# A new order of the steps on five engines, and other numbers of matmuls on zeros

**Profile.** One profiled execution on the slowest core, in us unless ns is written; L12 is line 12 of the kernel. 1 busy time (PEld: TensorE's weight loads), 2 busy tenths in 40 slices (PEclk: granted clock), 3 DMA queues, 4 the chain that ended last, 5 costly groups with the idle time before them and its releaser, 6 DMA issues.

```text
span 136.9 us, 3006 instructions; the slowest of 8 cores (133.3 to 136.9 us)
## 1 busy us (share of the span) xinstructions
PE 127.4 (93%) x1099; PEld 114.6 (84%) x1099; DVE 96.9 (71%) x258; ACT 63.8 (47%) x145; POOL 55.9 (41%) x78
## 2 busy tenths in 40 slices
PE   6999985798999959989999999999999999999991
PEld 4757864796999958979999989888889889999991
DVE  1678999975798789969688995863556427618762
ACT  0458946128878724781646293343133124323430
POOL 5336169702552293684542003183532333414400
PEclk9999999559999999999999999999999999999999
DMA  7689999860679992611300466040050120400202
GB/s 100 181 186 244 284 217 261 246 204 2 156 111 145 200 313 64 215 52 68 117 0 0 125 181 240 0 127 31 0 153 2 59 96 5 153 0 0 81 0 77
DMA packets 10307, 16.08 MB, mean 117 GB/s; under 512 B 1234, under 2 KB 6580, under 8 KB 10292
## 3 DMA queue, kind: packets, MB, share of 16 engines
q1 hardware_dynamic: 9716, 15.62, 41.9%
q10 hardware_dynamic: 576, 0.26, 1.9%
HBM read 15.32 MB, written 0.56 MB: 116 GB/s over the span
## 4 chain that ended last, share of the span: by engine, by line
PE 71%; DVE 13%; issue 4%; SPq 3%; DMA 3%; ACT 2%; POOL 1%; DVEq 0%; POOLq 0%
PE ffn_ps L933 15%; PE ffn_ps L934 13%; PE ffn_ps L935 13%; PE att_ps L933 8%; PE att_ps L935 8%; PE att_ps L934 8%; DMA k_block<-in_keys 3%; DVE w_lo L826 3%; PE att_ps L996 2%; SPq L406 1%; DVE stats L709 1%; DVE x_norm L775 1%; PE att_ps L983 1%; DVE resid L766 1%; PE att_ps L973 1%
## 5 line engine op out<-in xcount | busy, mean ns | idle before, releaser
L933 PE MATMUL ffn_ps<-x2t_hi,w_hi 128*128 128x256 f32 (+1 forms) x108 | 34.5, 319 | 2.9 <-DVE hidden L869 1.5
L934 PE MATMUL ffn_ps<-x2t_lo,w_hi 128*128 128x256 f32 (+1 forms) x108 | 33.3, 308 | 0.0
L935 PE MATMUL ffn_ps<-x2t_hi,w_lo 128*128 128x256 f32 (+1 forms) x108 | 33.2, 307 | 0.0
L933 PEld LDWEIGHTS ffn_ps<-x2t_hi,w_hi 128*128 128x128 f32 x108 | 21.4, 198 | 4.3 <-issue 2.0
L544 POOL TENSOR_TENSOR probs<-probs,spread 128x512 f32<-128x512 f32 x8 | 10.3, 1291 | 29.0 <-DVE probs L833 29.0
L935 PEld LDWEIGHTS ffn_ps<-x2t_hi,w_lo 128*128 128x128 f32 x108 | 21.4, 198 | 0.8
L934 PEld LDWEIGHTS ffn_ps<-x2t_lo,w_hi 128*128 128x128 f32 x108 | 21.5, 199 | 0.5
L551 POOL TENSOR_TENSOR w_lo<-raw,w_hi 128x256 fp32r<-128x256 f32 (+1 forms) x22 | 16.8, 782 | 10.9 <-ACT w_hi L644 10.9
L673 ACT ACTIVATE hidden<-ffn_ps 128x256 fp32r<-128x256 f32 (+2 forms) x28 | 11.3, 412 | 16.1 <-DVE ffn_ps L861 14.0
L544 POOL TENSOR_TENSOR act_one<-act_one,spread 128x256 f32<-128x256 f32 x15 | 11.6, 776 | 15.2 <-DVE act_one L833 12.8
L644 ACT ACTIVATE w_hi<-raw 128x768 fp32r<-128x768 f32 x21 | 17.4, 839 | 0.0
(11 more groups left out here) (131 smaller groups left out, 268.9 us busy)
## 6 DMA issues: line engine op xcount, KB each, us to landing
raw<-in_weights SPq DMA_DIRECT2D x21, 384.0 KB, 5.6
spread<-combine_rows SPq DMA_DIRECT2D x8, 512.0 KB, 4.2
v_raw<-in_values SPq DMA_DIRECT2D x4, 264.0 KB, 5.0
k_block<-in_keys SPq DMA_DIRECT2D x12, 64.0 KB, 4.3
resid<-in_x SPq DMA_DIRECT2D x4, 128.0 KB, 3.2
out<-resid SPq DMA_DIRECT2D x4, 128.0 KB, 1.8
k_block<-in_keys ACTq DMA_DIRECT2D x4, 64.0 KB, 4.4
raw<-in_last_gate_up SPq DMA_DIRECT2D x1, 128.0 KB, 6.3
```

Of the source, the lines that this page charges most:

```text
L933: nc.tensor.matmul(out_ap, a_hi, b_hi, start=first, stop=False, skip_group_check=True)
L934: nc.tensor.matmul(out_ap, a_hi, b_lo, start=False, stop=False, skip_group_check=True)
L935: return nc.tensor.matmul(out_ap, a_lo, b_hi, start=False, stop=last, skip_group_check=True)
```

**Old kernel.**

| what | value |
|---|---|
| time, median of 2 runs | 139.41 us (139.19 to 139.62) |
| the profiled execution's own time | 138.67 us |
| its span, slowest core (core 5) | 136.9 us; the cores lie between 133.3 and 136.9 us |
| busy, core 5 | TensorE 127.4, weight loads 114.6, VectorE 96.9, ScalarE 63.8, GpSimd 55.9 us |
| granted clock of core 5 at 20-25, 25-30, 30-35 us | 0.89, 0.50, 0.93; elsewhere 0.92 to 1.00 |
| the same of core 4 | 1.00, 1.00, 1.00 |
| granted clock of core 2 at 80-95 us | 0.92; from 0 to 80 and from 95 to 134 us 1.00 |
| four matmuls of route:0; two of queries:2, core 5 | 0.59 us; 0.38 us |
| one matmul of a down or gate_up step to the next, at 1.00 and at 0.50 | 0.12 and 0.21 us |
| one down step of one group at the end (six matmuls) | 0.7 us |
| gate_up:35 ends, down:35 starts, TensorE ends, core 5 | 128.4, 133.4, 134.1 us |
| last wait of a gate_up before it runs dense | 1.49 us at 51.40 us, for VectorE's lo step, which stands behind choose:2 |

**Computes.**

```python
# x: (64, 64, 256), ctx_2048: (64, 64, 256); per core 8 batches = 512 tokens = 4 pairs of batches
x = x + tanh(g_xattn[0]) * mha(layernorm(x), ctx_2048, ctx_2048)   # 16 heads of 16, causal, keys = values = ctx
h = layernorm(x)
x = x + tanh(g_ffn[0]) * ffn(h)
# ffn: 16 experts 256 -> 128 -> 256, and one shared part 256 -> 704 -> 256
probs = softmax(h @ w_router); w, ids = top_k(probs, 4); combine = one_hot(ids) @ (w / sum(w))
act = silu(einsum("th,ehf->tef", h, w_gate)) * einsum("th,ehf->tef", h, w_up)
moe = einsum("tef,efh->th", act * combine[:, :, None], w_down)
shared = (silu(h @ w_sh_gate) * (h @ w_sh_up)) @ w_sh_down
out = moe + sigmoid(h @ w_sh_expert_gate) * shared
```

**Patch.** The order of the steps is another on all five engines (TensorE, SyncE's transfers, GpSimd, ScalarE, VectorE); the steps themselves are the same. Of the zeros, score:0 has 7 instead of 5, turn0:0 4 instead of 8, turn1:1 6 instead of 5, value0:1 8 instead of 6, project:0 14 instead of 8, project:1 5 instead of 8: 55 zeros after steps instead of 51. LAST_OF keeps its value here. The diff is cut to TensorE, the first third of ScalarE, VectorE and the zeros.

```diff
@@ -44,7 +44,7 @@
 LAST_NARROW = JOINT + CHUNKS - NARROW
 FIRST_OF = (0, NARROW)
 GATED_FROM = (SHARED_CHUNKS, JOINT)
-LAST_OF = (LAST_NARROW - 1, TAIL)
+LAST_OF = (LAST_NARROW - 1 if NARROW < CHUNKS else NARROW - 1, TAIL)
...
 ORDER = {
     "PE":
         "queries:0 mask:0 score:0 queries:1 mask:1 score:1 turn0:0 turn1:0 value0:0 value1:0 turn1:1 turn0:1 "
-        "value1:1 value0:1 project:0 queries:2 route:0 project:1 gate_up:0 route:1 gate_up:1 weigh:0 "
-        "gate_up:2 weigh:1 mask:2 score:2 down:0 gate_up:3 gate_up:4 turn0:2 down:1 value0:2 turn1:2 "
-        "gate_up:5 queries:3 value1:2 gate_up:6 gate_up:7 down:2 project:2 down:3 route:2 gate_up:8 down:4 "
-        "gate_up:9 weigh:2 down:5 mask:3 score:3 gate_up:10 down:6 down:7 gate_up:11 turn1:3 turn0:3 value1:3 "
-        "value0:3 down:8 gate_up:12 down:9 down:10 project:3 gate_up:13 down:11 route:3 gate_up:14 gate_up:15 "
-        "down:12 gate_up:16 down:13 gate_up:17 weigh:3 down:14 gate_up:18 gate_up:19 gate_up:20 down:15 "
-        "down:16 down:17 gate_up:21 down:18 down:19 gate_up:22 down:20 gate_up:23 down:21 gate_up:24 down:22 "
-        "gate_up:25 down:23 down:24 gate_up:26 gate_up:27 down:25 gate_up:28 gate_up:29 gate_up:30 down:26 "
-        "down:27 gate_up:31 gate_up:32 gate_up:33 gate_up:34 gate_up:35 down:28 down:29 down:30 down:31 "
-        "down:32 down:33 down:34 down:35",
+        "value1:1 value0:1 project:0 project:1 route:0 queries:2 gate_up:0 route:1 gate_up:1 weigh:0 "
+        "gate_up:2 weigh:1 mask:2 score:2 down:0 gate_up:3 gate_up:4 down:1 turn0:2 turn1:2 value0:2 value1:2 "
+        "gate_up:5 gate_up:6 gate_up:7 down:2 project:2 down:3 queries:3 route:2 gate_up:8 down:4 gate_up:9 "
+        "weigh:2 down:5 mask:3 score:3 gate_up:10 down:6 down:7 gate_up:11 turn1:3 turn0:3 value1:3 value0:3 "
+        "gate_up:12 down:8 down:9 down:10 project:3 gate_up:13 route:3 down:11 gate_up:14 gate_up:15 down:12 "
+        "weigh:3 down:13 gate_up:16 down:14 gate_up:17 gate_up:18 down:15 gate_up:19 gate_up:20 down:16 "
+        "down:17 gate_up:21 down:18 down:19 gate_up:22 down:20 gate_up:23 down:21 gate_up:24 down:22 "
+        "gate_up:25 down:23 down:24 gate_up:26 gate_up:27 down:25 gate_up:28 gate_up:29 gate_up:30 gate_up:31 "
+        "down:26 down:27 gate_up:32 gate_up:33 down:28 gate_up:34 gate_up:35 down:29 down:30 down:31 down:32 "
+        "down:33 down:34 down:35",
...
     "ACT":
-        "query_copy:0 copy1:0 query_copy:1 gates:0 exp0:0 copy1:1 exp1:0 turned0:0 weights:0 turned1:0 exp1:1 "
-        "exp0:1 weights:1 turned1:1 turned0:1 weights:2 hidden_hi:0 weights:3 hidden_copy:0 weights:4 "
-        "hidden_hi:1 weights:5 route_exp:0 hidden_copy:1 act:0 route_exp:1 weigh:0 act:1 query_copy:2 "
-        "weights:6 weigh:1 hi:0 weights:7 act:2 copy0:2 hi:1 copy1:2 weights:8 hi:2 exp0:2 act:3 act:4 "
...
+        "query_copy:0 copy1:0 query_copy:1 exp0:0 copy1:1 exp1:0 turned0:0 weights:0 turned1:0 exp1:1 gates:0 "
+        "exp0:1 turned1:1 weights:1 turned0:1 weights:2 hidden_hi:0 weights:3 hidden_copy:0 hidden_hi:1 "
+        "route_exp:0 hidden_copy:1 act:0 weights:4 weights:5 route_exp:1 act:1 query_copy:2 weights:6 weigh:0 "
+        "weigh:1 act:2 hi:0 weights:7 copy0:2 hi:1 copy1:2 weights:8 act:3 hi:2 exp0:2 act:4 exp1:2 hi:3 "
...
     "DVE":
-        "norm1:0 center1:0 norm1:1 norm1:2 center1:1 max0:0 shift0:0 max1:0 max0:1 max1:1 norm1:3 shift0:1 "
-        "scale0:0 weights:0 scale1:0 center1:2 residual:0 weights:1 scale1:1 scale0:1 center2:0 residual:1 "
-        "hidden_in:0 weights:2 center2:1 weights:3 weights:4 hidden_in:1 choose:0 combine:0 choose:1 gated:0 "
-        "combine:1 up:0 center1:3 gated:1 lo:0 weights:5 up:1 max0:2 gated:2 lo:1 up:2 max1:2 weights:6 "
-        "gated:3 lo:2 up:3 gated:4 up:4 weights:7 weights:8 lo:3 scale0:2 lo:4 scale1:2 residual:2 gated:5 "
-        "up:5 center2:2 gated:6 weights:9 lo:5 gated:7 up:6 choose:2 lo:6 up:7 combine:2 gated:8 weights:10 "
-        "weights:11 gated:9 lo:7 up:8 gate_sums:0 max1:3 max0:3 lo:8 up:9 lo:9 gated:10 weights:12 up:10 "
-        "gated:11 scale1:3 lo:10 scale0:3 residual:3 weights:13 center2:3 up:11 gated:12 lo:11 up:12 gated:13 "
-        "lo:12 choose:3 up:13 gated:14 up:14 lo:13 gated:15 lo:14 up:15 weights:14 combine:3 gated:16 lo:15 "
-        "up:16 weights:15 lo:16 weights:16 gated:17 weights:17 gated:18 up:17 up:18 gated:19 weights:18 lo:17 "
-        "up:19 weights:19 lo:18 lo:19 gated:20 up:20 weights:20 lo:20 gated:21 gate_sums:1 up:21 lo:21 "
-        "gated:22 up:22 lo:22 gated:23 up:23 weights:21 lo:23 gated:24 up:24 lo:24 gated:25 up:25 lo:25 "
-        "gated:26 up:26 gated:27 lo:26 up:27 gated:28 gated:29 up:28 lo:27 up:29 gated:30 lo:28 gated:31 "
-        "up:30 lo:29 gated:32 up:31 lo:30 up:32 gated:33 finish:0 gated:34 lo:31 gated:35 up:33 up:34 lo:32 "
-        "up:35 lo:33 lo:34 lo:35 finish:1",
+        "norm1:0 center1:0 norm1:1 norm1:2 center1:1 max0:0 max1:0 shift0:0 max0:1 max1:1 norm1:3 shift0:1 "
+        "weights:0 scale0:0 scale1:0 center1:2 residual:0 weights:1 scale1:1 scale0:1 center2:0 residual:1 "
+        "weights:2 hidden_in:0 center2:1 weights:3 hidden_in:1 choose:0 combine:0 choose:1 gated:0 combine:1 "
+        "up:0 weights:4 gated:1 gated:2 lo:0 up:1 weights:5 max0:2 lo:1 up:2 max1:2 gated:3 lo:2 up:3 "
+        "weights:6 gated:4 up:4 lo:3 weights:7 weights:8 scale0:2 scale1:2 lo:4 residual:2 gated:5 center1:3 "
+        "up:5 center2:2 gated:6 weights:9 lo:5 gated:7 up:6 choose:2 lo:6 up:7 combine:2 weights:10 gated:8 "
+        "weights:11 gated:9 lo:7 gate_sums:0 up:8 max1:3 max0:3 lo:8 up:9 lo:9 gated:10 weights:12 gated:11 "
+        "weights:13 up:10 scale1:3 scale0:3 residual:3 lo:10 center2:3 up:11 gated:12 lo:11 up:12 gated:13 "
+        "lo:12 choose:3 up:13 combine:3 lo:13 gated:14 gated:15 up:14 up:15 weights:14 lo:14 weights:15 "
+        "gated:16 lo:15 weights:16 up:16 lo:16 weights:17 gated:17 up:17 gated:18 up:18 lo:17 weights:18 "
+        "gated:19 lo:18 up:19 lo:19 gated:20 up:20 weights:19 lo:20 gated:21 gate_sums:1 up:21 weights:20 "
+        "lo:21 gated:22 up:22 lo:22 gated:23 up:23 weights:21 lo:23 gated:24 up:24 lo:24 gated:25 up:25 lo:25 "
+        "gated:26 up:26 gated:27 lo:26 up:27 lo:27 gated:28 gated:29 up:28 gated:30 lo:28 up:29 finish:0 "
+        "gated:31 gated:32 lo:29 up:30 up:31 up:32 lo:30 gated:33 gated:34 lo:31 lo:32 up:33 up:34 lo:33 "
+        "gated:35 lo:34 up:35 lo:35 finish:1",
...
-WARM = {("start", 0): 24, ("queries", 0): 3, ("score", 0): 5, ("turn0", 0): 8, ("turn1", 0): 1, ("value0", 0): 4, ("turn1", 1): 5, ("turn0", 1): 3, ("value0", 1): 6, ("project", 0): 8, ("project", 1): 8}
+WARM = {("start", 0): 24, ("queries", 0): 3, ("score", 0): 7, ("turn0", 0): 4, ("turn1", 0): 1, ("value0", 0): 4, ("turn1", 1): 6, ("turn0", 1): 3, ("value0", 1): 8, ("project", 0): 14, ("project", 1): 5}
```

**Outcome.** Run time went down by 1.7%.

The kernel after takes 135.72 us (median of 11 runs, 134.97 to 138.13). The kernel before took 138.56 us (median of its 10 runs by then). The ratio is 0.9831, with a 95% interval of 0.9778 to 0.9883: 1.7% faster. On the 139.41 us that the forecast started from this is 137.05 us. Ratios here are formed without disturbed runs, medians are over all runs, so the two need not agree in the last digit.

A forecast was written before the change was run, and what follows sets the result against it. TensorE was taken to bound the kernel from gate_up:0 on, the slowest core setting the time. Core 5 falls by 3.4 + 0.9 - 0.4 to 133.0 us, a core like core 2 sets 135.0; predicted 137.1 us, range 135.4 to 139.4.

The forecast's parts named there:

- The gain of 2.3 us: Whole kernel: a gain of 1.9 to 2.8 us of 139.41, most likely 2.3 us, giving 137.1 us.
- the sum of the forecast: Core 5 falls by 3.4 + 0.9 - 0.4 to 133.0 us; a core like core 2 then sets 135.0 us.
- the low clock at 25 to 30 us goes: TensorE after gate_up:0 starts: the low stretch goes on most cores; on core 5 it had lost 3.4 us.
- the zeros help to fill the stretch: Ahead of gate_up:0: 14 instead of 8 zeros after project:0, five after project:1, help fill the gaps; no separate size.
- gate_up:0 starts 0.9 us earlier: Head: hidden_in:1 on VectorE behind one weight split, not two; TensorE's row then allows a start about 0.9 us earlier.
- the rest nets to little: Beyond the head: the other order changes nearly cancel, with the new end covered and perhaps 0.4 us returned by center1:3.
- the strongest way to the other side: Clock drops elsewhere on the slowest core, or gaps open at 45 to 55 us: 140.5 us; chance of slower 0.06.
- VectorE's stretch gets longer by 0.4 us: VectorE-bound stretch at 45 to 51 us: moving center1:3 into it may return 0.4 us of the gain.
- a core with a dip in the dense part then sets the time: Dense part: a core like core 2 sets the time, at 135.5 - 0.5 = 135.0 us or a little less.
- the new end costs nothing: End: gate_up:34 and :35 come after down:28; seven down steps of 0.7 us still cover the element-wise chain.

**Why the time was forecast right, and which steps behind it were not.**

**Main cause.** The time is that of the slowest of eight cores, and in the kernel before TensorE had two waits, either of which could make a core the slowest. One was 1.38 us ahead of the first gate_up matmul, at 24.8 us, after which four of eight cores ran at a lower clock (0.50 of full speed at 25 to 30 us on the worst). The other was up to 1.66 us at about 50 us: the load of the experts' combine weights stood behind two weight loads in SyncE's queue, GpSimd's multiply by them waited up to 3.26 us for it, VectorE waited for GpSimd and TensorE for VectorE. The change takes both away. With only its moves ahead of the first gate_up (the second transpose before route and queries on TensorE, one weight split later on VectorE) and its numbers of zeros the kernel was slower, 1.0111 times before. With only that load issued earlier and ScalarE's split of the two weight chunks put later to match, it was 0.9993 times. With both sets it was 0.9814 times (0.9748 to 0.9879), as large a gain as the change's 0.9831 (0.9778 to 0.9883). The two ratios are from different rounds, and that of both sets from a chip on which the kernel before was slower (a median of 139.65 instead of 138.56 us), so whether the rest of the order adds something is not shown. Nor is what the earlier load is worth without the head moves: it took the stretch from mask:2 to mask:3 from 20.0 to 19.1 us, but the edit that did so also gave all eight cores a new wait of 0.91 us behind it, after which three of them fell to a lower clock. The whole change has no such wait.

**The gain of 2.3 us (139.41 to 137.1) was right in size:** 0.9831 of 139.41 is 137.05 us. The way to it was right in part only: the sum of the forecast ends at a slowest core of 135.0 us, 1.9 us below before, and the step from there to 2.3 us has no term. That the number came out is in part luck, as the step on the slowest core below shows.

**That the low clock at 25 to 30 us goes: right, but not sufficient.** After, no core shows it. With ten more zero matmuls in the gap alone no core of the profiled execution showed it either, yet the kernel took 1.0003 times before: the slowest core was then one at full clock that stood 1.87 us at the second wait.

**That the zeros help to fill the stretch: wrong as a cause.** With the new numbers of zeros in the old order the ratio was 0.9991, with the new order and the old zeros 0.9819. What closed the gap were real steps put into it, and VectorE's step that TensorE waited for coming 1.9 us earlier (22.35 instead of 24.21 us on core 5), behind one weight split instead of two.

**That gate_up:0 starts 0.9 us earlier: right in mechanism, too small.** On core 5, from the first transpose of this stretch to gate_up:0 it is 4.18 us instead of 5.62 us, 1.44 us less; over the eight cores the start of gate_up:0 moves from 24.8 to 23.4 us on the mean. The forecast gives no working for its 0.9 us. Whoever adds the durations of the zeros, route and queries (0.71, 0.52 and 0.42 us after) gets too much time: their starts and that of gate_up:0 lie 0.55, 0.37 and 0.28 us apart.

**That the rest nets to little: this is the step that failed.** The forecast put the wait at 50 us down to VectorE's own load (choose:2 in front of lo:6) and expected it to stay, with 0.4 us more. On all six cores that had this wait it hung on a transfer as well: with the load issued earlier and nothing else changed, no core waits there by 0.2 us or more, choose:2 as it was. With the head moves alone gate_up:0 starts at 23.15 to 24.11 instead of 24.66 to 24.95 us, the load lands 1.0 us earlier where TensorE is 2.0 us earlier, the wait grows from 1.66 us at most to 1.89 us, the clock of that core falls to 0.50 at 50 to 55 us, and the kernel is slower by 1.1%. By the reasoning of the forecast this kernel should have had all of the gain. The forecast named gaps at 45 to 55 us and a clock that falls elsewhere as the strongest way to the other side, but did not see that the change's new order of transfers is what prevents it: with that load alone put back in the new order, the stretch from mask:2 to mask:3 took 21.4 us on the mean of eight cores instead of 19.9, and one core fell to a clock of 0.80.

**That VectorE's stretch gets longer by 0.4 us: longer, but not shown to be for the reason given.** From mask:2 to mask:3 TensorE has the same steps in both kernels. On core 4 of before, whose clock stays full and which does not stand for the load, it takes 19.10 us; after, the seven cores which do not stand for the load take 19.4 to 20.3 us, 0.3 to 1.2 us more. The forecast named center1:3, moved to 45 to 51 us. On core 5 it takes 0.40 us at 40.6 us, and 0.55 us of the waiting comes at 31 us, ahead of it, so it can't be the cause of that part; no run moves center1:3 alone. On the mean of all eight cores the stretch did not get longer (20.0 and 19.9 us), as the wait for the load went.

**That a core with a dip in the dense part then sets the time, at about 135.0 us: the number came out, the step was mis-sized.** The forecast let a core without the low clock at the head fall by 0.5 us (135.5 to 135.0). Core 2, which it meant, fell by 2.9 us, from 135.5 to 132.6 us: 2.1 us of it were gained by mask:2, 0.4 us between mask:2 and mask:3 and the rest behind. The 134.6 us of the slowest core are those of another, core 6, with a longer dip than any core had before, at 0.81 of its clock at 80 to 90 us with TensorE busy throughout. In seven of the twelve executions whose cores are on record the slowest core spans 133.2 to 133.8 us. That an under-estimated gain met a longer dip in the profiled execution is luck.

**That the new end costs nothing: right.** From mask:3 to the last matmul, the end included, the cores with full clock take 80.2 us before and 79.7 us after.

**What to carry to other kernels.**

When the time is the slowest of many cores and each has several independent chances of a bad event (a wait with a clock that falls behind it), removing one of them may show nothing at all (1.0003 here with the first gap filled), or even a loss (1.0111). The gain may show only with all of them gone. So list every wait of the bottleneck engine on every core, not on the slowest alone, and follow each upwards until it ends at a transfer or at work: a wait that seems to be a busy engine's may hang on a load two engines further up. And when work is pulled earlier, check which transfer it will meet next: moving a load in the queue moves the others back, so the engine that consumes those has to be reordered with it, or it blocks what stands behind them in its own order. Before a partial edit without a gain is called worthless, look in its trace for a wait that it made itself: here one of 0.91 us on every core used up the 0.9 us won ahead of it.

**What the runs showed of the hardware that was not expected.**

- Short waits are enough to lose the clock, but not always. Behind the same 1.38 us of idle time four cores fell to the lower of the two levels (1.2 instead of 2.4 GHz) and four did not; in the profiled execution of another kernel with the same wait none did, and with 0.29 us at that place none did. A wait of 0.91 to 0.92 us on all eight cores was followed by a fall on one core in one kernel and on three in another. One core (0.68 at 30 to 35 us, in the kernel with the head moves alone) fell behind three waits of 0.23, 0.45 and 0.44 us within 3 us, and three others of that kernel with the same three waits (0.22 to 0.29, 0.45, 0.44 us) did not.
- Zeros in a gap go with a kept clock: with 18 instead of 8 all eight cores show 1.00 at 20 to 35 us in the profiled execution, and cores 4 to 7 had a mean clock under 0.99 in 4 of 40 cases instead of 24 of 76.
- In the dense stretch there is another state: 0.81 of full clock with TensorE busy all the time, on cores 6 and 7 after at 80 to 90 us, while cores 4 and 5 have 1.00. The Trainium skill, page "TensorE: Matmul & The Clock Gate", section "Seeing it yourself", tells of a current limiter that takes a whole die to 13/16 (0.8125) once three of its cores run dense matmuls. The level agrees with the trace; the whole die does not, as half of its cores stay at 1.00 in the same microseconds. The clocks of 0.93, 0.81, 0.81 and 0.88 in four stretches of 5 us on core 6 are 2.9 us of missing clock, but the cost was less: from mask:3 to the last matmul cores 6 and 7 take 81.4 us, cores 4 and 5 79.7 us.
- The transfer spread:0 needed 6.5 to 9.8 us from issue to landing before, where the median of the eight such loads of core 5 was 4.2 us: on core 5 of before the transfer engines were then busy at a share of 0.99 (40 to 45 us) and 0.97 (45 to 50 us).
